# Preparation of a fused transformer block: wider first products, later waits for W and A, loads and copies moved

**Trace summary.** One profiled execution on the slowest core, in us unless ns is written; L12 is line 12 of the kernel. 1 busy time (PEld: TensorE's weight loads), 2 busy tenths in 40 slices (PEclk: granted clock), 3 DMA queues, 4 the chain that ended last, 5 costly groups with the idle time before them and its releaser, 6 DMA issues.

```text
span 1341.7 us, 33549 instructions
## 1 busy us (share of the span) xinstructions
PE 1263.1 (94%) x11823; PEld 722.7 (54%) x11823; DVE 1031.7 (77%) x2358; ACT 886.6 (66%) x1760; POOL 304.3 (23%) x342
## 2 busy tenths in 40 slices
PE   7999858999999999999999999899999999999997
PEld 4788624555555555555555555444444444444443
DVE  4578657989999899998999999677666676666763
ACT  3468336877878778787787877755655656555562
POOL 3268311111122111122111221101212112121121
PEclk7679978999999999999999999999999999999999
DMA  8522112232232322323232221221121111211111
GB/s 179 132 69 61 38 46 65 61 115 84 91 102 72 115 82 91 98 75 115 72 101 92 81 98 48 100 66 45 44 86 46 44 43 43 74 55 43 43 44 36
DMA packets 71154, 100.45 MB, mean 75 GB/s; under 512 B 20272, under 2 KB 49104, under 8 KB 70992
## 3 DMA queue, kind: packets, MB, share of 16 engines
q1 hardware_dynamic: 70976, 97.57, 23.2%
q10 hardware_dynamic: 112, 1.99, 0.6%
HBM read 57.06 MB, written 23.07 MB: 60 GB/s over the span
## 4 chain that ended last, share of the span: by engine, by line
PE 82%; DVE 7%; issue 3%; DMA 3%; ACT 2%; SPq 1%; POOL 0%; ACTq 0%; DVEq 0%; POOLq 0%
PE scores L1826 16%; PE ring L1417 10%; PE ring L1470 9%; PE heads_out L1458 8%; PE scores L1839 7%; PE heads_out L1839 7%; PE ring L1430 5%; PE scores L1446 5%; PE scores L613 3%; PE ring L1852 2%; PE ring L1399 2%; PE ring L1387 2%; DMA space<-WT_in 1%; DVE x2s L1287 1%; PE ring L1863 1%
## 5 line engine op out<-in xcount | busy, mean ns | idle before, releaser
L968 ACT ACTIVATE pt<-scores 128x1024 f32<-128x1024 f32 x256 | 264.0, 1033 | 144.7 <-PE scores L1446 143.3
L1643 ACT ACTIVATE g<-scores,b1s 128x512 f32<-128x512 f32 x144 | 98.4, 686 | 124.2 <-PE scores L1826 123.7
L1417 PE MATMUL ring<-wh,hha 128*128 128x432 f16 x384 | 136.5, 356 | 33.7 <-DVE hha L1171 32.4
L1756 DVE CAST gh<-g 128x512 f16<-128x512 f32 x144 | 70.3, 488 | 115.3 <-ACT g L1643 114.9
L1826 PE MATMUL scores<-hh,wh 128*128 128x512 f16 x432 | 151.6, 381 | 2.7 <-DVE hh L1746 2.1
L1458 PE MATMUL heads_out<-pt,va 128*32 128x256 f32 x2048 | 137.0, 385 | 2.4 <-ACT OT L977 2.4
L1758 DVE TENSOR_TENSOR pt<-g,gh 128x512 f16<-128x512 f32 x144 | 115.9, 805 | 4.9
L1826 PE MATMUL scores<-hh,wl 128*128 128x512 f16 x288 | 109.8, 381 | 0.0
L1826 PE MATMUL scores<-hl,wh 128*128 128x512 f16 x288 | 109.8, 381 | 0.0
L1470 PE MATMUL ring<-oh,wh 128*128 128x256 f16 x384 | 105.6, 275 | 1.7 <-DVE ol L1277 1.6
L1470 PE MATMUL ring<-ol,wh 128*128 128x256 f16 x384 | 104.7, 273 | 0.0
(11 more groups left out here) (270 smaller groups left out, 3146.4 us busy)
## 6 DMA issues: line engine op xcount, KB each, us to landing
recs<-recs_d SPq DMA_DIRECT2D x128, 128.0 KB, 2.6
xs<-x_in SPq DMA_DIRECT2D x32, 384.0 KB, 3.2
x1k<-x SPq DMA_DIRECT2D x32, 384.0 KB, 2.9
x_d<-x2s SPq DMA_DIRECT2D x32, 384.0 KB, 2.4
y_out<-ys SPq DMA_DIRECT2D x32, 256.0 KB, 2.8
Gb<-G SPq DMA_DIRECT2D x64, 96.0 KB, 3.0
xp<-x_d SPq DMA_DIRECT2D x8, 768.0 KB, 4.8
pt<-x_d SPq DMA_DIRECT2D x8, 768.0 KB, 4.6
```

The source lines that it names most:

```text
L968: nc.scalar.activation(pt[hp % 4][:].rearrange("p e k t -> p (e k t)"), SP[hp % 2][:].rearrange("p e n -> p (e n)"), ACT.Exp).then_inc(p_s ...
L1417: mm = nc.tensor.matmul(o[:, 0:432], x[p][:, k, 128 * t:128 * t + 128], w[:, k, c], start=(n == 0), stop=(n == 6))
L1643: nc.scalar.activation(g[j % 3][:], H1[j % 3][:], ACT.Gelu_apprx_tanh, bias=b1[:, j:j + 1], scale=1.0 / WS).then_inc(g_sb, 1)
L1756: nc.vector.tensor_copy(gh[:, j], g[j % 3][:]).then_inc(gh_sb, 1)
```

**Starting point.**

| what | value |
|---|---|
| median of 3 runs | 1346.42 us (1345.1 to 1347.82) |
| the profiled execution: its own time / its span | 1343.43 us / 1341.7 us |
| PE busy | 1263.1 us (94%) |
| DVE / ACT / POOL busy | 1031.7 (77%) / 886.6 (66%) / 304.3 (23%) us |
| granted TensorE clock, mean | 0.965 |
| chain that ended last | PE 82%, DVE 7%, issue 3%, DMA 3%, ACT 2% |

**Computes.**

```python
# layer 0: N = 288, D = 64
v = silu(cond) @ W.T + b                  # 2016 values per batch
A = skew(v)                               # 32 skew-symmetric 64 x 64 matrices
R = expm(A)
U, _ = qr(P)                              # P is 288 x 64
z = x @ U
x = x + (z @ R - z) @ U.T
# layer 1: 16 heads of 18
shift_msa, scale_msa, gate_msa, shift_mlp, scale_mlp, gate_mlp = split(silu(c) @ ada_w.T + ada_b, 6)
h = rmsnorm(x, g1) * (1 + scale_msa) + shift_msa
q, k, v = split(h @ qkv_w.T + qkv_b); q, k = rmsnorm(q, qg) / sqrt(18), rmsnorm(k, kg)
x = x + tanh(gate_msa) * (softmax(q @ k.T) @ v @ proj_w.T + proj_b)
h2 = rmsnorm(x, g2) * (1 + scale_mlp) + shift_mlp
x = x + tanh(gate_mlp) * (gelu(h2 @ fc1_w.T + fc1_b) @ fc2_w.T + fc2_b)
```

**Patch.** The products with W begin at steps 6 and 12 in place of 4 and 10, the units at step 21 in place of 20, and the small setup at 8 in place of 12. Steps with the first half of W get two spare matmuls. The first eight units multiply by a matrix that is read twice (128 moving columns) and write both halves of their PSUM tile. A goes to memory in one transfer for each half in place of four, and `skew` and the copies into BD on ScalarE are spread over four steps (skew at 19 to 22, the copies at 20 to 23) in place of standing all in step 17 and in step 18. The load of the modulation's weights is issued by SyncE behind the fourth piece of the other weights, in place of by ScalarE in step 18. x of the first two batches is loaded by SyncE at the end of the preparation, in buffers of its own, and b1 later. Of the 16 copies of G, four are made by TensorE behind the first qkv product in place of ahead of it, with eight spare matmuls ahead of that product, and six are taken out of PSUM at other places.

```diff
-VALUES, EXPM, MODULATION, SETUP = (4, 10), 20, (46, 53), 12
+VALUES, EXPM, MODULATION, SETUP = (6, 12), 21, (46, 53), 8
...
                 sp.wait_ge(v_sb, hf + 1)
-                for g in range(4):
-                    c = slice((4 * hf + g) * 512, (4 * hf + g + 1) * 512)
-                    sp.dma_start(dram["A"][:, c], vall[32 * g:32 * g + 32, hf]).then_inc(v_out, 16)
-                sp.wait_ge(v_out, 64 * hf + 64)
+                sp.dma_start(dram["A"][:, 2048 * hf:2048 * hf + 2048].rearrange("b (g n) -> g b n", g=4), vall[:, hf]).then_inc(v_out, 16)
+                sp.wait_ge(v_out, 16 * hf + 16)
...
                 sp.dma_start(wraw[:, k % RAW], io["weights"][:, k * PIECE:(k + 1) * PIECE]).then_inc(raw_in[k % RAW], 16)
+                if k == RAW - 1:
+                    sp.dma_start(adaw, io["adaT"].rearrange("r k (m n) -> r k m n", m=6)).then_inc(ada_in, 16)
+            for p in range(2):
+                sp.dma_start(keep["xs"][:, p], io["x"][p]).then_inc(keep["x_in"][p], 16)
...
                 gain(s)
-                if s == EXPM - 2:
+                if 0 <= s - EXPM + 1 < CH:
+                    c = s - EXPM + 1
                     act.wait_ge(masks, 2)
-                    for c in range(CH):
-                        act.wait_ge(ac_sb, c + 1)
-                        nc.scalar.activation(BD[lo, CH * c:CH * c + CH, lo], Ac[lo, CH * c:CH * c + CH], ACT.Copy).then_inc(bd_act, 1)
-                    act.dma_start(adaw, io["adaT"].rearrange("r k (m n) -> r k m n", m=6)).then_inc(ada_in, 16)
+                    act.wait_ge(ac_sb, c + 1)
+                    nc.scalar.activation(BD[lo, CH * c:CH * c + CH, lo], Ac[lo, CH * c:CH * c + CH], ACT.Copy).then_inc(bd_act, 1)
...
-            def skew():
+            def skew(c):
                 dve.wait_ge(a_in, 64)
                 dve.wait_ge(masks, 2)
-                for c in range(CH):
-                    q = slice(CH * c, CH * c + CH)
-                    nc.vector.tensor_tensor(Ac[:, q], Ald[:, q], mask[:, None, :].broadcast_to([128, CH, D]), ALU.mult).then_inc(ac_sb, 1)
+                q = slice(CH * c, CH * c + CH)
+                nc.vector.tensor_tensor(Ac[:, q], Ald[:, q], mask[:, None, :].broadcast_to([128, CH, D]), ALU.mult).then_inc(ac_sb, 1)
...
-                if s == EXPM - 3:
-                    skew()
+                if 0 <= s - EXPM + 2 < CH:
+                    skew(s - EXPM + 2)
...
-                    if k == 0:
-                        mm = nc.tensor.matmul(o[:, 0:D], BD[:, q], Ac[:, q], start=True, stop=True)
-                    elif k == 1:
-                        mm = nc.tensor.matmul(o[:, D:2 * D], BD[:, q], Ac[:, q], start=True, stop=True)
+                    if k < 2:
+                        mm = nc.tensor.matmul(o.rearrange("p (e n) -> p e n", e=2), BD[:, q], Ac[:, q:q + 1].broadcast_to([128, 2, D]),
+                                              start=True, stop=True)
...
-            def busy():
-
-                for _ in range(4):
+            def busy(n=4):
+
+                for _ in range(n):
...
-                elif not VALUES[0] <= s < VALUES[1] + KT:
+                elif VALUES[0] <= s < VALUES[1]:
+                    busy(2)
+                elif not VALUES[1] <= s < VALUES[1] + KT:
                     busy()
...
-                sp.dma_start(xs[p][:], io["x"][s].rearrange("o r k t -> (o r) k t")).then_inc(x_in[p], 16)
+                if not fixed(m, 0) and not fixed(m, 1):
+                    sp.dma_start(xs[p], io["x"][s].rearrange("o r k t -> (o r) k t")).then_inc(x_in[p], 16)
...
                 load(batch(3))
+                if fixed(centre, 0):
+                    sp.dma_start(keep["b1"][:], io["b1"]).then_inc(keep["b1_in"], 16)
...
             sp.wait_ge(ready, 2)
-            sp.dma_start(keep["b1"][:], io["b1"]).then_inc(keep["b1_in"], 16)
...
 # attention, ScalarE
                 squares(batch(1), 1)
-                if fixed(centre, -1):
-                    basis(12)
-                    basis(14)
...
                 high(batch(1), 2)
+                if fixed(centre, -1):
+                    basis(8)
+                    basis(10)
                 high_halves(batch(0), 1)
                 exponential(batch(0), 0)
                 head_squares(batch(1), 0)
+                if fixed(centre, -1):
+                    basis(12)
+                    basis(14)
                 exponential(batch(0), 1)
                 squares(batch(2), 0)
-                if fixed(centre, -2):
-                    basis(8)
-                    basis(10)
...
 # attention, VectorE
                 kv_out(batch(1), 0)
+                if fixed(centre, -1):
+                    basis(13)
+                    basis(15)
...
                 add_x(batch(2), 1)
-                if fixed(centre, -2):
-                    for q in range(9, 16, 2):
-                        basis(q)
...
                 reciprocals(batch(0))
+                if fixed(centre, -2):
+                    basis(9)
+                    basis(11)
                 qk_out(batch(2), 0)
...
 # attention, TensorE
                 square_sum(batch(2), centre)
-                if fixed(centre, -2):
-                    for q in range(12, 16):
-                        basis(q)
...
                 project(batch(-1), 2, centre)
+                if fixed(centre, -2):
+                    for _ in range(8):
+                        nc.tensor.matmul(OP[:, 0:128], keep["ones"][:], keep["ones"][:], start=True, stop=True)
                 qkv(batch(2), 0, 0, centre)
+                if fixed(centre, -2):
+                    for q in range(12, 16):
+                        basis(q)
```

More of the change, by code:

```diff
@@ L789, in attention @@
         TH = T // 2
-        xs = [sb(f"xs{p}", [R, KT, T]) for p in range(2)]
+        xs = [keep["xs"][:, p] for p in range(2)]
         Gb = [sb(f"Gb{p}", [128, W]) for p in range(2)]
@@ L827, in attention @@
         rb = {u: RB[k % 3] for k, (u, _) in enumerate(ORDER)}
-        x_in = [sem("x_in0"), sem("x_in1")]
+        x_in = keep["x_in"]
         keep_in = [sem("keep_in0"), sem("keep_in1")]
@@ L1547, in sem @@
             return sems.enter_context(nc.semaphore(name))
-        sq = sb("sqm", [R, KT, T2])
+        sq = keep["xs"][:].rearrange("r p k t -> r (p k t)").rearrange("r (k n) -> r k n", k=KT)
         sqa, ms, ln, ry, ru, rv, rs = [sb(n, [R, T2]) for n in ("sqam", "msm", "lnm", "rym", "rum", "rvm", "rsm")]
@@ L1921, in build @@
         keep |= {"pt": sb("pt", [128, 4, 2, 2, T]), "stk": sb("stk", [128, 2, 2 * H, 64], F16), "va": [sb(f"va{p}", [128, 2, H, 32]) for p in range(2)],
-                 "id16": sb("id16", [128, 128], F16), "bq": sb("bq", [128, QKV]), "gk": sb("gk", [128, 4]), "gv": sb("gv", [128, 2, 2, H])}
+                 "id16": sb("id16", [128, 128], F16), "bq": sb("bq", [128, QKV]), "gk": sb("gk", [128, 4]), "gv": sb("gv", [128, 2, 2, H]), "xs": sb("xs", [R, 2, KT, T])}
         keep |= {"scores": [ctx.enter_context(nc.psum_tensor(f"scores{j}", [128, 2, 512], F32)) for j in range(2)],
@@ L1926, in build @@
         keep |= {n: sem(n) for n in ("g_act", "g_dve", "ready", "setup_in", "setup_pool", "setup_dve", "pair_in", "b1_in", "ms_sb")}
-        keep |= {"x2_out": [sem(f"x2_out{p}") for p in range(2)]}
+        keep |= {"x_in": [sem(f"x_in{p}") for p in range(2)], "x2_out": [sem(f"x2_out{p}") for p in range(2)]}
         first = prepare(nc, io, dram, keep, sems)
```

**Estimate beforehand.** The prediction took a chain of 64 steps, paced by TensorE at its granted clock, to bound the preparation, and TensorE the rest. Gains of 4 + 3 + 11 + 4 - 1, about 21 us, gave 1325 us, between 1315 and 1335.

**Effect.** The kernel now needs 0.8% less time.

The changed kernel takes 1334.6 us (median of 5 runs, 1331.81 to 1339.08) against 1346.42 us before: a ratio of 0.992 with a 95% interval of 0.9895 to 0.9946, 11.8 us less in the medians and 10.8 us by the ratio, about half of the 21 us that were forecast. The profiled execution is the longest of the five (1339.08 us, span 1337.4 us), and that of the kernel before took 1343.43 us, less than any of its five runs, so the two profiled spans lie only 4.3 us apart. Single executions of one kernel spread by 10 us and more here (the kernel before ran from 1332 to 1349 us on another chip, with a mean granted clock of 0.980 and 0.967); mechanisms are therefore read from the traces, step by step.

What follows compares the result with a forecast made beforehand.

Steps and rivals of the forecast that it cites:

- The copies of A, ScalarE's issue and the two steps ahead of each wait for W: Preparation's chain: spreading copies and moving the issue to SyncE frees about 4 us; two steps before each wait, 2 to 4.
- The clock in the units: Preparation, from unit 0, eleven steps of 29.2 us: 128-column products lift the granted clock from 0.50, saving some 11 us.
- One more unit behind the recursion: End of the preparation: one more unit falls behind the recursion, a cost of about 1 us.
- The copies of G behind the first qkv product: Start of attention: moving four G copies behind that product, with spare matmuls ahead and earlier x, gives 3 to 5 us.
- The forecast sum of 21 us: Whole change, all in the preparation and attention's start: 4 + 3 + 11 + 4 - 1, about 21 us.
- The slots of attention merely start earlier: Behind the first 200 us: slots and MLP are bound by TensorE and only start earlier; no gain of their own.

**Why half of the forecast gain did not come.**

**The main cause.** The preparation is a recursion of 64 steps; the units, the products of the matrix exponential of A, are hung on them, one to a step from step 21 on (20 before). The change made the kernel 11.8 us faster (1346.42 to 1334.6 us), not 21, because one of its moved numbers put a new wait on this chain. The small setup went from step 12 to step 8, where VectorE, which works in program order, must have gk, the q and k gains. Gk's load stands in SyncE's queue behind the eight loads of W and lands at 29.1 us; VectorE reached it at 22.4 us and waited 6.72 us, and the recursion stood with it. TensorE's granted clock, 1.00 until 25 us, was 0.50 from there to 56 us, and steps took 2.7 to 3.0 us in place of 1.6 to 1.7. With the setup alone put back at step 12, step 20 came at 46.68 us in place of 58.89, the recursion ended 5.8 us earlier, and the time was 1328.8 us, 18.3 us under the kernel before on the same chip.

**A second wait lay behind the first.** With the setup put back, the chain ran into the single transfers of A (6.47 and 5.93 us in a row) and VectorE stood 5.0 us for A at step 19, after which the clock was 0.50 from 45 to 62 us. In the changed kernel's trace VectorE did not wait for A, as the steps were late enough. With A in four transfers again as well, the recursion ended at 121.55 us, 17.8 us before the kernel of the start, and the time was 1325.9 us, 18.0 us under the kernel before on that chip. The times of the changed kernel and of these two runs have overlapping intervals against before (0.992, 0.988, 0.9865); it is the positions in the traces that set the causes apart.

The prediction, point by point:

- *The copies of A, ScalarE's issue and the two steps ahead of each wait for W give about 7 us by the units.* This is the step that failed. In the changed kernel step 20 was 6.3 us later than before (58.89 against 52.55 us). The move of the setup was listed as a part of the change and given no price; the question "has its operand landed by step 8?" was not asked. It put 6.72 us of wait and a clock of 0.50 for 31 us on the chain. With setup and transfers put back, step 20 came 6.3 us earlier than before (46.27 us): the term itself was sized about right. The merging of A's transfers was given no price either, and it made the way of A to memory longer (6.47 us for one transfer, about 3.2 us for four).
- *The clock in the units gives some 11 us.* Right in size: steps 20 to 31 took 29.2 us and take 17.8, 11.4 us less. The reason was wrong in part. The change has 128 columns and no wait just ahead of the units, and the prediction credited the columns. With 64 columns and the rest as changed, the units ran at 1.00 as well (60 to 74 us). What counted in the changed kernel, as far as these traces show, is that nothing holds TensorE up just before them: in the kernel before, VectorE's copies of A and ScalarE's issue did, and the clock was 0.50 from 50 us (the two rows below). In the runs where a wait for A had brought the clock to 0.50, it was back at 62 us with 128 columns and at 76 with 64, so the columns were worth 5.65 us of recursion there.

```profile
48.00:50.00 2.00, 0.60 (x5) 0.55 (x6) 0.14 (x1) 1.47 (x6) 0.00 (x0) 0.97 0.77 181
50.00:52.00 2.00, 2.00 (x13) 1.77 (x13) 0.79 (x4) 1.44 (x5) 0.00 (x0) 0.50 1.16 280
```

- *One more unit behind the recursion costs 1 us.* From its end to the first product with x it took 1.1 us more (22.6 against 21.5), and that the size agrees is in part luck: TensorE's wait for G, the tiles that attention reads, was 1.2 us shorter there (1.59 us of idle time in place of 2.78), as SyncE's issue of x's load (1.06 us) no longer stood ahead of G's. The late unit also put ScalarE's load of the function table behind its copy, 1.7 us later against the recursion's end than before (its rows stand at the end of this part), and TensorE waited 1.8 us for what came behind it.
- *The copies of G behind the first qkv product give 3 to 5 us.* Right: from the first x product to the first qkv product 17.5 us became 14.1, and with the copies put back (and the eight spare matmuls taken out) it was 17.5 again. What each of these two gives by itself was not measured.
- *The forecast sum of 21 us* was approached by the kernel with the setup at step 12 and A in four transfers: 18.0 us under the kernel before on the same chip, with an interval that reaches from 6 to 30 us.
- *The slots of attention merely start earlier.* This holds for most of them. By attention's first exponential the changed kernel's trace is 8.0 us ahead of the trace before, and from 314 to 820 us its exponentials stay 6.6 to 6.8 us ahead. At the MLP's first product the lead is 4.1 us (874.90 against 878.97 us): in one of the last slots of this trace a transfer of row sums to memory took 4.63 us (2.7 in the median), TensorE stood 1.95 us, and the clock was 0.57 from 844 to 848 us. The trace before has no such wait there. How the 11.8 us between the medians divide, single traces do not settle.

ScalarE's timeline in the changed kernel, the last copy of a unit and the load of the table:

```profile
136.03 0.42 ACT L348 ACTIVATE pt<-XY 64x256 f32<-64x256 f32 x1 [1.29 <-DVE XY L454]
136.47 1.28 ACT L379 ACT_TABLE_LOAD   x1
```

The Trainium skill, "ScalarE: Activation LUTs", section "What ACT_TABLE_LOAD costs", gives about 1283 ns for such a load; the 1.28 us here agree.

**What to carry to other kernels.**

An operation moved ahead in an engine's program takes its waits along: before moving it, look up when its operands land. Here the load of 0.5 KB behind the eight loads of W landed only at 29.1 us, 16.2 us after its issue. A wait of several microseconds on TensorE's chain was paid twice here, once as the wait and once in the granted clock behind it, so a wait in a stretch at full clock cost more than the same wait in a stretch that was slow anyway: the early setup put step 20 12.2 us later in the changed kernel, and 2.9 us later when it alone was put into the kernel before. When one wait hides another, putting the first back gives only the difference: read the trace of that run for the next one before judging the size.

**What the runs showed of the hardware.**

One transfer of 256 KB from 128 partitions of the on-chip buffer to memory, written as "b (g n) -> g b n", took 6.47 us; four of 64 KB each, with the same rows of 2 KB, landed in 1.7 us apiece and, with their issues (1.9 us), were done in about 3.2 us. The busy share of the 16 DMA engines in tenths, in 40 slices of the stretch, for the single transfer (28 to 34.6 us, with the setup put back) and for the four (35.9 to 39.3 us, kernel before):

```profile
DMA  0020000125205701022411322222222110001000
```

```profile
DMA  0000000000669220007892238982076931000000
```

The single one keeps some two tenths of the DMA engines busy for most of its time, the four up to nine. The Trainium skill, "DMA: Bandwidth & Descriptors", section "Why a DMA increments its semaphore by 16 and not by 1", says that a transfer issued by SyncE uses as many engines, up to 16, as divide the slowest dimension of both sides; the merged one has 4 there on one side, so 4 engines, and the small ones 32 on both, so 16; the two tenths and the nine of the traces agree.

The clock did not follow TensorE's waits in one fixed way. Six traces have the same wait of 1.80 us in the inverse (behind ScalarE's table). Behind it the clock stayed at 1.00 in three of them (the changed kernel, and the two with 64 columns in the first eight units), and in the other three it fell to 0.50, for 4 to 14 us. With setup and transfers put back it was so for longest, from 126 to 139 us; with the late unit's 1.1 us, that is why 17.8 us at the recursion's end were 11.2 at the first x product. Waits of 1.0 and 1.3 us for W left the clock at 1.00, and waits of 1.8 and 1.9 us for W were followed by 0.50.
